# A graph layer's two dense attention softmaxes on one core: order of the ELU, LayerNorm and transpose steps changed

## The edit

In words: the lags of layer 1 become 7 for the ELU's exponential and for the output; the normalisation stays. The LayerNorm's roots and its ends are done in groups of tiles, (0, 1) at head 0 of tile 3, (2, 3) after the last head, and (4). PE makes the transposes of tile 0 behind the last head's transposes, ahead of the last two aggregates; their high part on ACT and low part on DVE come ahead of `weights_hi([4])` and of the last tile's normalisation, and `weights_lo([4])` behind that.

Layer 2 leaves the common loop. ACT takes the maximum with 0 (a relu from PSUM, scaled), DVE multiplies and takes the minimum in one pass; the rest of a tile, with its second LayerNorm, is done one tile later, between the next tile's minimum and its output. The LayerNorm's weight pass goes straight into `x2`. The projection's bias and the LayerNorm's `lno_b` are added by PE as two matmuls with a row of ones in the projection's groups, and x is added by DVE as the products leave PSUM; the five adds are gone. SP's expert pieces wait for the products and no more for the adds.

```diff
-        AGG_LAG, COPY_LAG, NORM_LAG, ELU_LAG, OUT_LAG = 2, (3, 0), (4, 2), (5, 2), (6, 2)
+        AGG_LAG, COPY_LAG, NORM_LAG, ELU_LAG, OUT_LAG = 2, 3, 4, 7, 7
+        LN_GROUPS = {2: (0, 1), 4: (2, 3), 5: (4,)}
...
-            sp.wait_ge(xagain_used, 1)
+            sp.wait_ge(mm_used, 50)
...
# ACT, layer 2
+                    for v in range(PT_SLOTS):
+                        copy_probs(v)
+                    for c in range(T + 1):
+                        if c < T:
+                            act.wait_ge(elu_min[l], c + 1)
+                            pv = ps[0:P, 4 + 2 * (c % 2):6 + 2 * (c % 2), 0:HALF]
+                            act.activation(elu_o2[:, :].rearrange("p (a d) -> p a d", a=2), pv, ACT.Relu,
+                                           scale=rden[:, c, 0:1]).then_inc(elu_max[l], 1)
+                            act.activation(elu_m2[:, :], elu_m2[:, :], ACT.Exp).then_inc(elu_exp[l], 1)
+                        if c == 0:
+                            copy_probs(PT_SLOTS)
+                        if c >= 3:
+                            transposed_hi(3, c - 3)
+                        if c >= 1:
+                            ln_sqrt(3, c - 1)
+                        if c < T:
+                            ln_sqrt(2, c)
+                    return
...
# ACT, layer 1
-                    if l == 0 and v == H * T - 1:
+                    if v == H * T - 1:
+                        transposed_hi(1, 0)
                         weights_hi([4])
-                        transposed_hi(1, 0)
...
-                    c, rest = divmod(u - OUT_LAG[l], H)
-                    if l == 0 and rest == 0 and 1 <= c <= T:
-                        ln_sqrt(1, c - 1)
+                    c, rest = divmod(u - OUT_LAG - 1, H)
+                    if rest == 0:
+                        for t in LN_GROUPS.get(c, ()):
+                            ln_sqrt(1, t)
...
# DVE, projection
-                    products_out(8 + q, x2, 3, "proj", tiles=(t,))
+                    dve.wait_ge(xagain_loaded, 16 * len(PARTS))
+                    u = 5 * (8 + q) + t
+                    dve.wait_ge(mm_full, u + 1)
+                    dve.tensor_tensor(x2[:, t, q * HALF:(q + 1) * HALF], ps[0:P, u % 4, 0:HALF],
+                                      b1[:, t, q * HALF:(q + 1) * HALF], ALU.add).then_inc(mm_used, 1)
...
# DVE, layer 1
-                    if l == 0 and rest == 0 and c == T:
-                        weights_lo([4])
+                    if rest == 0 and c == T:
+                        transposed_lo(1, 0)
...
+                        if c == T - 1:
+                            weights_lo([4])
...
+                    if u == H * T + OUT_LAG - 1:
+                        transposed_lo(1, 1)
...
+                        for t in LN_GROUPS[c]:
+                            ln_rstd(1, t)
+                            normalise_rows(t, b1[:, t, :]).then_inc(ln_done, 1)
...
# DVE, layer 2
-            def finish(c):
...
+            def second():
+
+                dve.wait_ge(mm_used, 50)
+                dve.memset(at[:, :, :, N:TP].bitcast(F32), 0.0)
+                dve.wait_ge(probs_ready[1], T)
+                after(dve.tensor_scalar(rden[:, :, 0:1], den[:, :, 0:1], 1e-30, None, ALU.max))
+                after(dve.reciprocal(rden[:, :, 0:1], rden[:, :, 0:1]))
+                for c in range(T + 1):
+                    if c < T:
+                        dve.wait_ge(agg_full[1], c + 1)
+                        pv = ps[0:P, 4 + 2 * (c % 2):6 + 2 * (c % 2), 0:HALF]
+                        dve.tensor_scalar(elu_m2[:, :].rearrange("p (a d) -> p a d", a=2), pv, rden[:, c, 0:1], 0.0,
+                                          ALU.mult, ALU.min).then_inc(elu_min[1], 1)
+                    if c >= 1:
+                        o = gnn[:, c - 1, :]
+                        ln_rstd(2, c - 1)
+                        after(dve.scalar_tensor_tensor(out=o, in0=o, scalar=mv[:, c - 1, 0:1], in1=rows[0:P, 0, :],
+                                                       op0=ALU.subtract, op1=ALU.mult))
+                        after(dve.scalar_tensor_tensor(out=x2[:, c - 1, :], in0=o, scalar=rstd[:, c - 1:c], in1=x2[:, c - 1, :],
+                                                       op0=ALU.mult, op1=ALU.add))
+                        ln_stats(c - 1, x2[:, c - 1, :])
+                    if c >= 3:
+                        transposed_lo(3, c - 3)
+                    if c < T:
+                        dve.wait_ge(elu_exp[1], c + 1)
+                        dve.wait_ge(elu_max[1], c + 1)
+                        dve.scalar_tensor_tensor(out=gnn[:, c, :], in0=elu_m2[:, :], scalar=-1.0, in1=elu_o2[:, :],
+                                                 op0=ALU.add, op1=ALU.add).then_inc(out_ready[1], 1)
+                        dve.wait_ge(out_ready[1], c + 1)
+                        ln_stats(c, gnn[:, c, :])
+                    if c >= 1:
+                        ln_rstd(3, c - 1)
+                        normalise(c - 1, x2[:, c - 1, :], xf[:, c - 1, :]).then_inc(ln_done, 1)
...
# PE
+                    if q >= 8:
+                        for r in (3, 1):
+                            pe.matmul(ps[0:P, u % 4, 0:HALF], ones_row[:, :], rows[0:1, r, (q - 8) * HALF:(q - 7) * HALF],
+                                      start=r == 3, stop=False)
...
+                    if l == 0 and u == H * T:
+                        transposes(1, 0, b1)
                     if v >= 0:
...
-                            pe.wait_ge(elu_min[l], c - 1)
+                            pe.wait_ge((elu_min, elu_max)[l][l], c - 1)
...
-            transposes(1, 0, b1)
             transposes(1, 1, b1)
```

More of the change, by code:

```diff
@@ L728, in dense @@
                         exps(u)
-                for u in range(H * T + OUT_LAG[l] + (2 if l == 0 else 0)):
-                    if l == 0 and u < H * T:
+                    for v in range(PT_SLOTS):
[15 more added lines that the diff above has]
+                            ln_sqrt(2, c)
@@ L731, in dense @@
+                    return
+                for u in range(H * T + OUT_LAG + 2):
+                    if u < H * T:
                         exps(u)
-                    v = u - COPY_LAG[l]
+                    v = u - COPY_LAG
                     if 0 <= v < H * T:
-                        act.wait_ge(pt_full[l], v + 1)
-                        if v >= PT_SLOTS:
-                            act.wait_ge(agg_full[l], v - PT_SLOTS + 1)
-                        m = v % PT_SLOTS
-                        act.copy(pt[:, m * N:(m + 1) * N], pt_psum(v)).then_inc(pt_copied[l], 1)
@@ L1130, in dense @@
                         probs(u)
-                for u in range(H * T + OUT_LAG[l] + (2 if l == 0 else 0)):
-                    if l == 0 and u < H * T:
+                    second()
+                    return
+                for u in range(H * T + OUT_LAG + 2):
+                    if u < H * T:
                         c, h = divmod(u, H)
@@ L1180, in dense @@
                         dve.wait_ge(elu_max[l], c + 1)
-                        if l == 0:
-                            last = dve.scalar_tensor_tensor(out=dest[:, c, :], in0=elu_m, scalar=-1.0, in1=elu_o,
-                                                            op0=ALU.add, op1=ALU.add)
-                        else:
-                            last = dve.tensor_tensor(dest[:, c, :], elu_m, elu_o, ALU.add)
-                        last.then_inc(out_ready[l], 1)
-                        dve.wait_ge(out_ready[l], c + 1)
@@ L1201, in finish @@
-            def finish(c):
-                o = gnn[:, c, :]
-                ln_stats(c, o)
-                ln_rstd(2, c)
-                after(normalise_rows(c, o))
-                after(dve.tensor_tensor(x2[:, c, :], x2[:, c, :], o, ALU.add))
-                if c >= 2:
-                    transposed_lo(3, c - 2)
-                ln_stats(c, x2[:, c, :])
-                ln_rstd(3, c)
-                normalise(c, x2[:, c, :], xf[:, c, :]).then_inc(ln_done, 1)
+                        dve.scalar_tensor_tensor(out=b1[:, c, :], in0=elu_m, scalar=-1.0, in1=elu_o,
+                                                 op0=ALU.add, op1=ALU.add).then_inc(out_ready[l], 1)
@@ L1215, in _ @@
             dve.wait_ge(counts_ready, 1)
-            dense(0, b1)
+            dense(0)
             for t in range(2, T):
```

81 lines of the change are left out of this document (31 added, 50 removed).

## The program it belongs to

```python
def gatv2(x, src, dst, Ws, bs, Wd, bd, attn):
    fs = (x @ Ws + bs).reshape(-1, H, D)
    fd = (x @ Wd + bd).reshape(-1, H, D)
    e = jax.nn.leaky_relu(fs[src] + fd[dst], 0.2)
    logits = jnp.einsum('ehd,hd->eh', e, attn)
    ...softmax of the logits over the edges of one dst: alpha...
    out = jax.ops.segment_sum(alpha[:, :, None] * fs[src], dst, num_segments=N)
    return jax.nn.elu(out)
h = gatv2(xn, ..., 8 heads).reshape(N, DIM)
h = layer_norm(h + xn, ln1_w, ln1_b)
gnn = layer_norm(gatv2(h, ..., 1 head), lno_w, lno_b)
x = x + gnn + mixer(xn)            # mixer ends with out @ proj_w.T + proj_b
x = x + moe(_layernorm(x))         # gate, 8 routed experts (top 2), shared expert
```

## Baseline

| | us |
|---|---|
| median of 3 runs | 1414.26 (1414.21 to 1416.88) |
| profiled execution: device time | 1414.86 |
| its span in the profile | 1413.1 |
| busy: PE / DVE / ACT / POOL | 1024.6 / 943.8 / 564.1 / 619.8 |
| exponentials of layer 1's last head end | 561.5 |
| first product of layer 2 | 577.08 |
| first aggregate of layer 2 read | 1038.58 |
| shared expert's first matmul | 1109.40 |

### One profiled run, no edit

One profiled execution on the slowest core, in us unless ns is written; L12 is line 12 of the kernel. 1 busy time (PEld: TensorE's weight loads), 2 busy tenths in 40 slices (PEclk: granted clock), 3 DMA queues, 4 the chain that ended last, 5 costly groups with the idle time before them and its releaser, 6 DMA issues.

```text
span 1413.1 us, 15862 instructions
## 1 busy us (share of the span) xinstructions
PE 1024.6 (73%) x5499; PEld 855.4 (61%) x5499; DVE 943.8 (67%) x1678; ACT 564.1 (40%) x735; POOL 619.8 (44%) x581
## 2 busy tenths in 40 slices
PE   5974455545551777798999999518267998999991
PEld 5963333333331676797777778418245997888881
DVE  6548777778774787544444444475488655999993
ACT  3314333333422788310444343310034423777770
POOL 0037777777772000004777777787400000333330
PEclk9999787677875788899999999858687799999995
DMA  9856666666666550237777766758412125999986
GB/s 337 344 190 185 200 196 197 199 200 195 196 193 175 140 137 25 72 103 252 220 220 219 231 183 185 256 164 236 127 71 66 57 101 222 388 408 403 400 353 186
DMA packets 85033, 290.85 MB, mean 206 GB/s; under 512 B 15970, under 2 KB 37768, under 8 KB 84341
## 3 DMA queue, kind: packets, MB, share of 16 engines
q0 software_dynamic: 34656, 145.11, 34.3%
q1 hardware_dynamic: 46822, 130.71, 27.1%
q10 hardware_dynamic: 3488, 14.16, 2.5%
HBM read 258.31 MB, written 31.62 MB: 205 GB/s over the span
## 4 chain that ended last, share of the span: by engine, by line
POOL 30%; PE 29%; DVE 13%; issue 12%; DMA 12%; ACT 4%; SPq 1%; DVEq 0%; ACTq 0%; POOLq 0%
POOL dense_logits L582 11%; POOL ring_s L571 10%; POOL ring_d L577 9%; PE ps L1436 9%; PE ps L1437 9%; PE ps L1438 9%; DMA ring_d<-table_dst,dst_i 7%; ACT de L724 2%; DVE ring_s L998 2%; DVE ring_s L1010 1%; DMA dl_b<-dense_logits 1%; DVE stats L888 1%; DMA y_in<-y_rows 1%; PE ps L1527 1%; DMA dl_a<-dense_logits 1%
## 5 line engine op out<-in xcount | busy, mean ns | idle before, releaser
L998 DVE TENSOR_TENSOR ring_s<-ring_s,ring_d 128x776 f32<-128x776 f32 (+1 forms) x168 | 162.1, 965 | 255.9 <-DMA ring_d<-table_dst,dst_i 255.9
L571 POOL DMA_INDIRECT ring_s<-table_src,src_i x168 | 173.6, 1033 | 328.0 <-DVE fd_stage L927 268.7
L1492 PE MATMUL ps<-hot_s,hot_d 128*125 128x512 f16 (+1 forms) x840 | 177.7, 374 | 163.3 <-DVE hot_s L1005 162.9
L1492 PEld LDWEIGHTS ps<-hot_s,hot_d 128*125 128x125 f16 x840 | 112.0, 173 | 229.2 <-DVE hot_s L1005 173.4
L582 POOL DMA_INDIRECT dense_logits<-logits,cell_i x168 | 204.4, 1217 | 51.4 <-issue 50.6
L577 POOL DMA_INDIRECT ring_d<-table_dst,dst_i x168 | 171.4, 1020 | 76.6 <-issue 50.6
L698 ACT ACTIVATE hot_d<-iota_h,dst_bias 128x626 f16<-128x626 f16 x84 | 68.5, 816 | 220.4 <-PE ps L1492 220.3
L610 POOL COPY gather_i<-lst 128x1 int32 (+1 forms) x16 | 7.4, 463 | 245.0 <-DVE lst L1356 149.9
L1436 PE MATMUL ps<-wp,at 128*125 128x384 f32 x300 | 105.3, 351 | 11.1 <-DVE xt L927 4.1
L1437 PE MATMUL ps<-wp,at 128*125 128x384 f32 x300 | 104.0, 347 | 0.0
L1438 PE MATMUL ps<-wp,at 128*125 128x384 f32 x300 | 103.6, 345 | 0.0
(11 more groups left out here) (248 smaller groups left out, 2341.9 us busy)
## 6 DMA issues: line engine op xcount, KB each, us to landing
eraw<-in_moe_w_dram SPq DMA_DIRECT2D x50, 768.0 KB, 6.7
raw<-in_moe_w_dram SPq DMA_DIRECT2D x44, 768.0 KB, 7.3
dense_logits<-neg ACTq DMA_DIRECT2D x1, 12288.0 KB, 44.5
mix_w<-in_qkv_wT_dram SPq DMA_DIRECT2D x18, 384.0 KB, 6.1
dl_a<-dense_logits SPq DMA_DIRECT2D x2, 2187.5 KB
dl_b<-dense_logits SPq DMA_DIRECT2D x2, 2187.5 KB
y_in<-y_rows SPq DMA_DIRECT2D x5, 672.0 KB
ring_s<-table_src,src_i POOLq DMA_INDIRECT x168, 4.2
```

The costliest lines, as they stand in the source:

```text
L571: pool.indirect_dma_start(out=ring_s[:, j, 0:WL[l]], out_offset=None, in_=table_src[l], in_offset=bass.IndirectOffsetOnAxis(ap=src_i[:, t: ...
L998: dve.tensor_tensor(ring_s[:, j, 0:WL[l]], ring_s[:, j, 0:WL[l]], ring_d[:, j, 0:WL[l]], ALU.add).then_inc(z_ready[l], 1)
L1492: last = pe.matmul(ps[0:P, b, o:o + s1 - s0], hot_d[:, j, c * P:(c + 1) * P], hot_s[:, j, s0:s1], start=start and (n <= 5 or n == 9), stop ...
```

## On the chip

Run time went down by 1.3%.

The changed kernel takes 1394.09 us (median of 4 runs, 1392.0 to 1399.78) where the kernel before takes 1414.24 (1409.69 to 1416.88) on the same chip. The ratio is 0.9867 with a 95% interval of [0.9835, 0.9898]: faster, by more than 0.2%, and the time lies in the range of the forecast (1391.2, 1385 to 1399). Two later series of the same changed kernel gave 1395.53 (after_again, 0.9879 [0.985, 0.9908]) and 1394.89 (after_third, 0.987 [0.9824, 0.9915]). So the change saves 17.5 to 20 us of the 23.1 that were forecast.

A forecast was written before the change was run, and what follows sets the result against it. No engine held half of the last-ending chain, so stages were read singly. Layer 1 saves 17.2 us, layer 2 saves 6.2, projection loses 0.3: 23.1 off 1414.3 gives 1391.2 us, range 1385 to 1399.

The forecast's parts named there:

- A: Layer 1, end of probs 11 to end of probs 27: forecast 40.3 us, 45.6 before.
- B: Layer 1, end of probs 27 to end of the last exponential: forecast 21.9 us, 31.8 before.
- C: Tail of layer 1, last exponential to first layer-2 product: forecast 13.5 us, saving 2.1.
- F: Edge loop, last gather of a source row to first maximum of layer 2's softmax: forecast 22.6 us, 22.3 before.
- G: Layer 2 dense, first maximum to start of the last normalisation (xf of tile 4): forecast 64.4 us, 74.7 before.
- 1 (gates at full clock): Layer 2's end: denser VectorE work leaves TensorE fewer pauses, so gates run at full clock; gain 32, 1382 us; chance 0.06.
- 2 (ScalarE stays the pace): Layer 1: the ELU wait only moves two heads on, 5 to 6 us lost, 1397 to 1402; chance 0.12.
- 3 (the projection late): Edge-loop projection: late landing of x or slow tensor engine, by up to 6 us, 1392 to 1398; chance 0.06.
- 4 and 5: Lower clock through all ten projection tiles, 1426 us, chance 0.03; nothing gained, within 3 us of before, chance 0.03.
- D: First product of layer 2 to first gather of a destination row: expected as before, 76.4 us.
- E: First gather of a destination row to last gather of a source row: expected as before, 345.9 us.
- I: Shared expert's first product to the end of the span: expected as before, 303.7 us.

The follow-up runs named there:

- lag_only: Kernel before with only layer 1's two lags changed (ELU two heads later, output one head later): 1401.37 us, one run.
- pair_only: Kernel before with only layer 1's roots and LayerNorm finishes grouped in pairs: 1400.67 us, one run.
- all_mended: Changed kernel with projection bias as before, fifth copy behind roots, two gates earlier, layer-1 tail finishes later, early PSUM evictions behind layer 1: 1379.72 us.
- gate_early: Changed kernel with the first two gates ahead of the transpose of tile 3 in layer 2: 1390.82 us.
- root_first: Changed kernel with ScalarE's fifth copy of layer 2's first tile behind the roots instead of ahead: 1390.74 us, one run.

## Looking back

### Why the prediction was right, point by point

1. **Layer 1, A: right.** Probs 11 to 19 took 17.7, 18.2 and 17.5 us in the three profiles (forecast 18.0), to 27 another 22.9, 21.9 and 22.4 (22.3). The 0.6 too much in the first is the first root: I counted it 1.3 ready early, and it is 0.96 late, since ScalarE stood 0.81 and 1.12 us for copies ahead of it.
2. **B: right, 0.1 to 1.4 too short.** 23.3, 23.3 and 22.0 against 21.9. The term that was too small in two of three is "waits for copies 0.5": within B ScalarE stands 1.5, 2.1 and 0.3 us for TensorE's transposes of the probabilities (4.9 us from 483 to 562 in after, above), and 0.7 to 1.3 us for the minimum (1.28 at 527.51). With both own waits gone, the third engine is the next one in line. All in all 64.0, 63.4 and 61.9 us from probs 11 to the last exponential, where I had put 62.
3. **C: right in size (13.5), wrong in cause.** I gave the 2.1 us to the earlier transposes and the reordering; lag_only and pair_only show 1.4 to 1.6 of it without them.
4. **Table loads: five instead of nine, as forecast.** Two loads with two roots between take 3.09 us (511.52 to 514.61), which is 1.28 + 0.48 + 1.28 and 0.05 more. The drain of another 1.38 us for every switch that the Trainium skill states ("ScalarE: Activation LUTs", What ACT_TABLE_LOAD costs) doesn't show here, so 5.2 us for four loads was the better figure than 10.6; pair_only's 7.3, which hold the loads saved and more, agree.
5. **Projection: wrong, 3.2 to 3.7 us lost instead of 0.3.** The load of x was right (VectorE waited 2.2 to 2.5, forecast 3.4, and GpSimd didn't wait for that). Two inputs of "TensorE resumes at 979.4: six tiles of 4.49 end at 1006.4" failed. A tile takes 4.84, as the two bias matmuls cost 1.67 and not 1.32: 0.64 for the second, as I had it, but 1.03 for the first. The price taken from neighbours of one kind left out the border between two kinds; what exactly costs 0.39 us there no run shows. And TensorE never stood still with four full banks: its fourth tile ends at 968.46, on the time axis of before 981.9, 2.5 later than I had it. With both, six tiles end 3.6 late (981.9 + 29.0 = 1010.9 against 1007.34), which is F's loss. I had seen that the margin was 0.9 us over ten tiles, and should have given a term with so thin a cover more than 0 to 2.
6. **Layer 2: right.** The late root 1.85 (1.9), the tile 8.57 (8.45), the end of xf 4 45.9 to 47.6 us behind the first read of an aggregate (48.1), VectorE 10.3 to 11.2 earlier over G (10.3), and 6.5 to 7.4 of it arrive (6.2). Relu on ScalarE takes 0.90 us where the maximum took 0.55 on VectorE, and VectorE's tile stays at 8.57. The Trainium skill's rule to give relu to VectorE ("ScalarE: Activation LUTs", Rules for kernel authors) agrees with the two durations. That the idle engine was still the cheaper place here is argued from VectorE being what a tile waits for; no run gives the relu back to VectorE.
7. **Rivals.** 1 (gates at full clock): no, the gate matmuls are still 0.21 us apart. 2 (ScalarE stays the pace): its small form only, in B. 3 (the projection late): this one happened, though from TensorE and not from the load. 4 and 5: no.
8. **Not forecast:** D (0.7 to 3.6 us longer, of which the fall of the clock behind the pause goes with 2.5 to 2.9 in two profiles), and E and I, which differ by up to 6 and 4 us between profiles. E holds GpSimd's 239 issues, whose busy time runs from 263.1 us (all_mended) to 268.3 (before) with no order that follows the edits. I is 303.6 to 307.8, shortest in before and lag_only and longest in gate_early. Both causes are open, and they set how well whole times tell edits of 2 us apart.

The sum: 23.1 forecast, 17.5 to 20.2 measured. Against the forecast F takes 3.0 to 3.5 us more, D 0.7 to 3.6, I 1.0 to 2.5 and B 0.1 to 1.4; on the other side G with H saves 0.4 to 1.2 more, and E is 0.9 to 4.0 shorter. So the mechanisms of the two dense parts were right, and the total came out as near as it did partly by luck, since E's gain was nobody's forecast and stands against F, D and I.

### What to carry to other kernels

When two engines wait for each other once a tile, remove both waits and look for the third engine right away: what remains after them (here 4.9 us for transposes) was hidden behind them in the profile before, where ScalarE had no such wait up to the last exponential. Work that is moved to an engine "with time free" has to be priced on that engine's pace in the loop that it joins, not on its sum: ten tiles at 4.20 us cost nothing here, and ten at 4.84 cost 3 to 4 us. And where an engine ends up waiting in front of work that others need, look at what else stands in its queue: two gates in a 7.7 us pause were worth 4.2 us.

### What the runs showed of the hardware

- A matmul with a single row of ones in fp32, 384 columns, cost 0.64 us behind another of its kind, and the first of a tile, behind a product of the other format, 1.03 us (tiles of 3.17, 4.20 and 4.84 us with none, one and two).
- The granted clock falls to its lower level at places that differ between profiles of one program: behind the same 2.9 us pause it was 0.50 in two profiles of the changed kernel and 1.00 in the third, and the first aggregate of layer 2 took 8.2 us to its read in one and 7.1 and 7.3 in the others (6.7 in root_first). Such a fall costs 1.5 to 3 us, as much as most single edits here.
